# A sparse-expert and linear-attention block on one core: all engine orders planned anew, quads of a group in any order

### What is the reference?

```python
x = x + 0.5 * ffn(layernorm(x))
x = x + attn(layernorm(x))
x = x + 0.5 * ffn(layernorm(x))

def ffn(x):                       # 8 experts, 2 chosen per token, 2 shared; inner width 128 each
    shared = swiglu(x, ws_gate, ws_up, ws_down)
    scores = sigmoid(x @ gate_weight.T)
    w, idx = top_k(scores, 2)
    w = w / (w.sum(-1, keepdims=True) + 1e-20) * 2.5
    routed = sum_over_chosen(w * (silu(x @ w_gate[e].T) * (x @ w_up[e].T)) @ w_down[e].T)
    return routed + shared

def attn(x):                      # shifted mix, then a linear recurrence along T per channel
    xk, xv, xr = (x * m + shifted(x) * (1 - m) for m in (mix_k, mix_v, mix_r))
    k, v, r = xk @ Wk.T, xv @ Wv.T, xr @ Wr.T
    state[t] = k[t] * v[t] + exp(time_decay) * state[t - 1]
    out[t] = r[t] * (time_first * k[t] * v[t] + state[t])
    return (layernorm(out) * ln_g + ln_b) @ Wo.T
```

### What was edited?

All constants that shift urgencies have new values; those of `LATER` lay between -66 and 78 and now lie between -981 and 688. Seven planned durations and two landing lags differ: GpSimd's `rstd`, `route_exp`, `scatter`, `gather`, `bias` and `rstd_o` are longer, ScalarE's `evac` shorter, and the landings of `scatter` (as seen by a fetch) and `gather` later. In the plan a gather comes after the stores of all quads of its group instead of after the last quad's. In the program, what was done at quad number 0 of a group (waits for the table, the scattered rows and weights) is done at whichever quad of the group comes first, and a gather waits up to whichever comes last. `out_resid` waits for its own `bias` by that task's place in GpSimd's order. The operations of the kernel, their shapes and the buffers stay. In the diff below the long lines are cut.

```diff
--- before.py
+++ after.py
@@ -233,27 +233,27 @@
 def schedule():
     plan = Plan()
 
-    LATER = {"bias": -6.3, "bonus": -53.3, "choose": 17.5, "combine": 1.0, "downE": -14.8, "evac": 17.4, "fetchA": 2.5, "fetchB": 36.2, "gate_upE": 1.8, "gate_upS": 0.6, "gatedE": 8.2, "gatedS": 2.6, "gatherA": 3.5,
...
-    T_LATER = (-3.2, 0.2, 12.0, -1.8, 3.6, 4.1, 2.4, 5.3, 12.6, -3.2, -4.1, -4.2, -6.1, -13.4, -5.3, -22.0)
-    A_LATER = (-3.4, 0.4, -11.1, -2.1, -14.2, -14.7, -19.1, -15.8, -19.6, -17.4, -24.0, -17.7, -21.2, -21.2, -28.9, -11.5)
-    B_LATER = (7.4, 15.7, -12.7, -4.0, 9.8, 4.4, 2.8, 10.9, 23.2, 48.0, 74.2, 65.5, 17.7, 54.6, 24.9, 30.2)
-    G_LATER = (-3.0, -4.9, -0.1, 11.8, -23.7, 20.7, -21.9, 25.5)
+    LATER = {"bias": 191.4, "bonus": -251.7, "choose": 13.2, "combine": 566.4, "downE": -502.1, "evac": 18.4, "fetchA": 433.3, "fetchB": -144.7, "gate_upE": 370.8, "gate_upS": 265.2, "gatedE": -176.4, "gatedS": -412.0,
...
+    T_LATER = (-152.5, 152.3, -373.5, 146.6, 226.3, -516.5, -68.4, -182.6, 613.3, 428.2, 615.5, -102.6, -82.4, 163.3, 33.6, 513.4)
+    A_LATER = (-170.4, -1218.8, 433.0, -563.5, 79.3, -253.8, 80.7, 130.1, -391.2, 22.4, -604.4, -924.4, -76.7, -266.2, -155.6, -148.7)
+    B_LATER = (-69.8, -570.3, -265.1, 204.8, 382.6, -653.7, -415.6, -333.6, -552.5, -165.4, -424.3, -464.7, 435.8, -249.4, 713.2, -146.0)
+    G_LATER = (52.1, -231.4, 329.6, 603.0, 298.4, -50.4, 403.2, -54.3)
 
     def add(engine, name, key, us, urgency, *after, **more):
         kind = name + key[0] if name in ("gate_up", "down", "gather", "fetch", "silu", "gated", "norm", "stats") and isinstance(key[0], str) else name
         plan.add(engine, name, key, us, urgency + LATER.get(kind, 0.0), *after, **more)
 
-    PACE = 32.3
-    FIRST_A = 6.9
-    FIRST_T = 111.2
-    A_LEAD = 243.5
-    A_GAP = 25.5
-    E_LEAD = 33.4
-    B_LAG = 73.4
-    EB_LAG = 59.1
-    E_GAP = 6.2
-    EB_GAP = 8.4
-    G_LAG = 84.0
+    PACE = 28.5
+    FIRST_A = -20.7
+    FIRST_T = 136.9
+    A_LEAD = 231.6
+    A_GAP = -53.8
+    E_LEAD = 44.1
+    B_LAG = 46.9
+    EB_LAG = 194.2
+    E_GAP = 1.9
+    EB_GAP = 11.6
+    G_LAG = 49.1
     t_at = {s: FIRST_T + PACE * s + T_LATER[s] for s in range(NSEQ)}
     a_at = {s: FIRST_A + 11.0 * s if group_of("A", s) < 2 else
             t_at[MEMBERS["A", group_of("A", s)][0]] - A_LEAD + A_GAP * (s - MEMBERS["A", group_of("A", s)][0])
@@ -283,7 +283,7 @@
     def moments(n, s, at, after):
         add("dve", "stats", (n, s), 2.1, at, after + [("rstd", (n, s - 1)) if s else None],
             not_before=at - 5 if n == "1" and group_of("A", s) >= 2 else 0.0)
-        add("pool", "rstd", (n, s), 1.4, at + 2, [("stats", (n, s)), ("norm", (n, s - 1)) if s else None])
+        add("pool", "rstd", (n, s), 1.62, at + 2, [("stats", (n, s)), ("norm", (n, s - 1)) if s else None])
 
     def rows_of(f, s, n, at):
         add("act", "norm", (n, s), 2.1, at + 5, [("rstd", (n, s))])
@@ -295,7 +295,7 @@
         add("dve", "resid", (f, s), 1.32, at + 27, [("down", ("S", f, s, c)) for c in range(NSH)])
         add("pe", "router", (f, s), 0.6, at + 18, [("turn_rows", (f, s)), ("w_lo", (0, 0))])
         add("dve", "top2", (f, s), 1.55, at + 20, [("router", (f, s))])
-        add("pool", "route_exp", (f, s), 1.7, at + 21, [("top2", (f, s))])
+        add("pool", "route_exp", (f, s), 1.95, at + 21, [("top2", (f, s))])
         add("dve", "choose", (f, s), 0.95, at + 22,
             [("top2", (f, s)), ("total", (f, group_of(f, s) - 2)) if first_of(f, s) and group_of(f, s) > 1 else None])
         add("pe", "rank", (f, s), 0.4, at + 23, [("choose", (f, s))])
@@ -304,7 +304,7 @@
         add("dve", "places", (f, s), 0.92, at + 24,
             [("rank", (f, s)), ("y_places", (f, group_of(f, s) - 2)) if first_of(f, s) and group_of(f, s) > 1 else None])
         for j in range(NT):
-            add("pool", "scatter", (f, s, j), 2.3, at + 26, [("places", (f, s))], lag=2.5)
+            add("pool", "scatter", (f, s, j), 2.6, at + 26, [("places", (f, s))], lag=2.5)
 
     def chunk(what, f, a, b, at, after):
         key = (what, f, a, b)
@@ -329,17 +329,17 @@
         scattered = [("scatter", (*fs, j)) for fs in rows for j in range(NT)]
         for q in range(QUADS[f, g]):
             add("sp", "fetch", (f, g, q), 1.42 * blocks_of(f, g, q), at - 10 + gap * q,
-                [("tails", (f, g)), ("table_out", (f, g))] + scattered, lag=1.8)
+                [("tails", (f, g)), ("table_out", (f, g))] + scattered, lag=2.2)
             key = ("E", f, g, q)
             chunk(*key, at + gap * q, [("fetch", (f, g, q)), ("w_lo", (3, 0))])
-            add("act", "evac", key, 1.1, at + gap * q + 8, [("down", key)])
+            add("act", "evac", key, 1.0, at + gap * q + 8, [("down", key)])
             add("sp", "y_store", (f, g, q), 0.6, at + gap * q + 9, [("evac", key)], lag=3.6)
 
     def gathered(f, s, at):
         g = group_of(f, s)
         for h in range(PARTS):
-            add("pool", "gather", (f, s, h), 2.4, at + h,
-                [("y_store", (f, g, QUADS[f, g] - 1)), ("y_places", (f, g))], lag=2.0)
+            add("pool", "gather", (f, s, h), 2.53, at + h,
+                [("y_store", (f, g, q)) for q in range(QUADS[f, g])] + [("y_places", (f, g))], lag=3.2)
             add("dve", "combine", (f, s, h), 0.98, at + 8 + h, [("gather", (f, s, h)), ("resid", (f, s)),
                                                               ("weights", (f, s))])
 
@@ -357,7 +357,7 @@
         gathered("A", s, at - 14)
         moments("2", s, at, [("combine", ("A", s, h)) for h in range(PARTS)])
         add("act", "norm", ("2", s), 2.1, at + 5, [("rstd", ("2", s))] + [back("bonus", s, m) for m in range(KC)])
-        add("pool", "bias", (s,), 2.5, at + 8, [("norm", ("2", s)), ("o_bias_out", ())])
+        add("pool", "bias", (s,), 2.66, at + 8, [("norm", ("2", s)), ("o_bias_out", ())])
         add("pe", "turn2", (s,), 1.05, at + 7, [("norm", ("2", s))])
         for m in range(KC):
             add("act", "part", (s, m), 1.85, at + 9 + m,
@@ -375,7 +375,7 @@
             add("dve", "receive", (s, m), 0.69, at + 27 + m, [("bonus", (s, m)), ("r_proj", (s, m))])
         add("pe", "scan_turn", (s,), 1.07, at + 30, [("receive", (s, m)) for m in range(KC)])
         add("dve", "stats_o", (s,), 2.1, at + 32, [("scan_turn", (s,)), back("rstd_o", s)])
-        add("pool", "rstd_o", (s,), 1.1, at + 34, [("stats_o", (s,)), back("out_resid", s)])
+        add("pool", "rstd_o", (s,), 1.4, at + 34, [("stats_o", (s,)), back("out_resid", s)])
         add("pe", "out_proj", (s,), 3.6, at + 33, [("receive", (s, m)) for m in range(KC)] + [("o_center", ())])
         add("dve", "out_resid", (s,), 1.75, at + 37, [("rstd_o", (s,)), ("out_proj", (s,)), ("bias", (s,))])
 
@@ -491,6 +491,9 @@
     shared_no = {key: i for i, key in enumerate(shared)}
     quads = list(streams["quads"])
     quad_no = {key: n for n, key in enumerate(quads)}
+    numbers = {fg: [quad_no[(*fg, q)] for q in range(QUADS[fg])] for fg in QUADS}
+    opens_group = {min(ns) for ns in numbers.values()}
+    last_quad = {fg: max(ns) for fg, ns in numbers.items()}
 
     fetched = [sum(blocks_of(*quads[i]) for i in range(n % N_XQ, n + 1, N_XQ)) for n in range(len(quads))]
     assert quads == [key[1:] for key in chunks if key[0] == "E"]
@@ -737,7 +740,7 @@
 
             def fetch(f, g, q):
                 n = quad_no[f, g, q]
-                if q == 0:
+                if n in opens_group:
                     sp.wait_ge(table_out, val("table_out", f, g))
                     n_rows = row_no[f, MEMBERS[f, g][-1]] + 1
                     for b in range(N_ROWS):
@@ -841,7 +844,7 @@
             def gather(f, s, h):
                 n, g_no = got_by[h].index((f, s, h)), group_of(f, s)
                 pool.wait_ge(y_placed, val("y_places", f, g_no))
-                n_quads = quad_no[f, g_no, QUADS[f, g_no] - 1] + 1
+                n_quads = last_quad[f, g_no] + 1
                 for b in range(N_Y):
                     pool.wait_ge(y_stored[b], 16 * uses(n_quads, b, N_Y))
                 if n > 0:
@@ -935,7 +938,7 @@
                     pe.wait_ge(lo_done, shared_no[key] + 1)
                 else:
                     pe.wait_ge(gated_done, i + 1)
-                if what == "E" and which[1] == 0:
+                if what == "E" and quad_no[(f, *which)] in opens_group:
                     for part in (1, 2):
                         pe.wait_ge(wd_in[part], 16 * (SPLITS[part][1] - SPLITS[part][0]))
                 first = what == "E" or which[1] == 0
@@ -1481,7 +1484,7 @@
 
             def out_resid(s):
                 dve.wait_ge(rstd_done["o"], s + 1)
-                dve.wait_ge(biased, s + 1)
+                dve.wait_ge(biased, val("bias", s))
                 for j in range(NT):
                     if j % 2 == 0:
                         dve.wait_ge(out_proj_done, 2 * s + j // 2 + 1)
```

(6 more changed lines are left out.)

### Where does the old version spend its time?

The page is one execution under the profiler, slowest core; times in us unless marked ns, Lnnn a source line. Parts: engine busy times, 40 slices in busy tenths (PEclk is TensorE's granted clock), DMA queues, the critical chain, the costliest instruction groups (busy, mean ns, idle before and its releaser), DMA issues.

```text
span 1279.5 us, 23262 instructions
## 1 busy us (share of the span) xinstructions
PE 991.1 (77%) x7488; PEld 696.8 (54%) x7488; DVE 788.2 (62%) x2485; ACT 412.1 (32%) x737; POOL 695.5 (54%) x684
## 2 busy tenths in 40 slices
PE   2767986889957876989867899778787997877560
PEld 1434663565835544657755576456465675656450
DVE  5855554979655875875247697554587885324233
ACT  5332441445313532423213354112233533212110
POOL 2766445764156885274256334754667455355555
PEclk9888988999979887999878899888988999878875
DMA  8668689673266632337777535764876346679974
GB/s 241 203 182 165 131 217 201 141 177 105 66 150 140 152 99 87 79 103 188 170 166 179 132 83 106 175 188 134 208 154 164 94 92 185 163 184 246 225 194 139
DMA packets 337989, 198.58 MB, mean 155 GB/s; under 512 B 251728, under 2 KB 319952, under 8 KB 337872
## 3 DMA queue, kind: packets, MB, share of 16 engines
q1 hardware_dynamic: 312432, 129.84, 41.8%
q0 software_dynamic: 24576, 67.14, 20.6%
q10 hardware_dynamic: 864, 0.12, 0.1%
HBM read 47.05 MB, written 92.27 MB: 109 GB/s over the span
## 4 chain that ended last, share of the span: by engine, by line
PE 51%; issue 18%; DVE 11%; another core or an unknown queue 7%; POOL 6%; DMA 3%; ACT 2%; SPq 1%; ACTq 0%; POOLq 0%; DVEq 0%
PE ps L1029 11%; PE ps L962 10%; PE ps L922 5%; PE ps L924 5%; PE ps L926 5%; PE ps L1063 3%; PE ps L895 2%; PE ps L893 2%; PE ps L894 2%; POOL xsB L835 2%; DVE acc L1254 2%; PE ps L954 1%; POOL y_got L852 1%; PE ps L958 1%
## 5 line engine op out<-in xcount | busy, mean ns | idle before, releaser
L922 PE MATMUL ps<-xq,w_hi 128*128 128x128 f16 x1248 | 238.2, 231 | 45.2 <-issue 37.8
L926 PE MATMUL ps<-xq,w_lo 128*128 128x128 f16 x1248 | 239.1, 231 | 35.7 <-issue 35.6
L924 PE MATMUL ps<-xq,w_hi 128*128 128x128 f16 x1248 | 238.9, 231 | 29.5 <-issue 29.2
L1227 DVE SCALAR_TENSOR_TENSOR hid<-ps,hid 128x512 f32<-128x512 f32 x144 | 97.2, 678 | 220.2 <-remote 112.3
L962 PE MATMUL ps<-wd,hid 128*128 x624 | 175.1, 425 | 33.2 <-ACT y_sb L1146 11.2
L1129 ACT ACTIVATE hid<-ps 128x512 f32<-128x512 f32 x144 | 85.1, 591 | 328.1 <-remote 185.2
L852 POOL DMA_INDIRECT y_got<-ysB,y_pos x128 | 124.9, 975 | 99.3 <-DVE acc L1254 50.4
L835 POOL DMA_INDIRECT xsB<-rows,pos x128 | 131.6, 1028 | 79.3 <-DVE pos L1384 43.1
L835 POOL DMA_INDIRECT xsA<-rows,pos x128 | 132.1, 1032 | 74.2 <-DVE pos L1384 38.8
L1254 DVE SCALAR_TENSOR_TENSOR acc<-y_got,share,acc 128x256 f32<-128x256 f32 x256 | 127.8, 507 | 58.3 <-DMA y_got<-ysB,y_pos 31.2
L962 PEld LDWEIGHTS ps<-wd,hid 128*128 128x128 f32 x624 | 128.0, 213 | 65.4 <-issue 47.2
(11 more groups left out here) (138 smaller groups left out, 1804.4 us busy)
## 6 DMA issues: line engine op xcount, KB each, us to landing
ysA<-y_sb SPq DMA_DIRECT2D x36, 512.0 KB
ysB<-y_sb SPq DMA_DIRECT2D x36, 512.0 KB
acc<-in_x_dram SPq DMA_DIRECT2D x16, 512.0 KB
out_dram<-acc SPq DMA_DIRECT2D x16, 512.0 KB
xsA<-zeros SPq DMA_DIRECT2D x36, 128.0 KB
xsB<-zeros SPq DMA_DIRECT2D x36, 128.0 KB
acc<-in_w_chunks_dram SPq DMA_DIRECT2D x10, 256.0 KB, 4.7
xq<-xsA SPq DMA_TRANSPOSE x156
```

Of the source, the lines that this page charges most:

```text
L922: nc.tensor.matmul(half, w_hi[2 * k + b][:, cols], hi, start=(j == 0 and k == 0), stop=False, skip_group_check=True)
L924: nc.tensor.matmul(half, w_hi[2 * k + b][:, cols], lo, start=False, stop=False, skip_group_check=True)
L926: mm = nc.tensor.matmul(half, w_lo[2 * k + b][:, cols], hi, start=False, stop=(j == many - 1 and k == KC - 1), skip_group_check=True)
L1227: v.scalar_tensor_tensor(out=hid[:, i % N_HID, some], in0=ps[:, bank_of("gate_up", key, 1), some], scalar=W_UNSCALE, in1=hid[:, i % N_HID, ...
```

### How long did it take before?

| | before |
|---|---|
| median of three runs | 1133.9 us (1128.15 to 1135.17) |
| span of the profiled execution | 1279.5 us |
| TensorE busy | 991.1 us (77%), 7488 matmuls |
| VectorE busy | 788.2 us (62%) |
| GpSimd busy | 695.5 us (54%) |
| ScalarE busy | 412.1 us (32%) |
| mean granted TensorE clock | 0.891 of full speed |
| DMA | 198.58 MB, mean 155 GB/s |

### Faster or slower?

Change in run time: -3.1%.

The kernel after takes 1096.72 us (median of four runs, 1094.78 to 1096.89), the kernel before 1131.66 us in the same comparison. The ratio is 0.969, 95% interval 0.9661 to 0.972: 34.9 us, or 3.1%, faster. The forecast of 12 us had the direction and about a third of the size.

The account below looks back on a forecast made before the run. The order of the tasks was taken to bound the kernel, at start, end and thin stretches between. About 6% of TensorE's 204 us idle time gives 12 us: 1133.9 - 12 is about 1122 us, range 1095 to 1150.

Parts of the forecast that it names:

- 6% of the idle time: TensorE's idle time outside the fixed start and drain, 204 us: a new plan wins back about 6%, giving 12 us.
- GpSimd called off the chain: GpSimd, 6% of the chain that ended last, was held to be off it except where results are late.
- 55 us short: Over 128 scatters and 128 gathers on GpSimd, the old plan's durations were 38 + 17 = 55 us short.
- TensorE's busy time, put at nothing: The change was said to remove no arithmetic and no bytes; the forecast gain came from TensorE's idle time only.
- The 204 us of idle time: TensorE's idle time in the first profile outside start and drain: 288 - 32 - 52 = 204 us.
- The start and the end: TensorE's idle time in the first 60 us (32.4 us) and last 80 us (51.6 us), taken as fixed start and drain.
- The wait for turned rows: A single TensorE wait of 23.6 us, which could be gone or be made anew.
- The way to a slower kernel: Later first gathers or last expert groups lengthen the drain by half its 51.6 us idle: 1160 us; slower by over 1%, 0.25.
- The quads in any order: In the new plan a group's quads can start with any one that suits; no separate size was given.

### Why the size was wrong and the direction right

The prediction had 12 us of gain, to 1122 us; the measured gain is 34.9 us, to 1096.7 us, 1.7 us above the lower end of the stated range of 1095 to 1150 us.

**The main cause.** The gain comes from an order that was searched for with durations near those that the chip has. The new plan counts 81 us more for GpSimd than the old one, 55 of them for its scatters and gathers. Planned again with the old durations, from the new plan's start times as priorities and with its order of the expert quads, the kernel took 1123.1 us and lost 26.4 of the 34.9 us; 188 of GpSimd's 368 tasks and 500 of VectorE's 814 had moved, by two and three places on average over all. And with the new durations, but the old order of the groups and constants searched anew near the old ones, it took 1103.1 us: 78% of the gain (2.43 of 3.1%) without what looks like the great difference between the two orders.

**How it works.** Every engine carries out a fixed order. Where a gather or scatter takes longer than planned, the combine behind it waits, and with it all that VectorE was to do next for TensorE. Over the whole run VectorE waited 123.8 us at combines for gathers to land before the change and 76.8 us after it; it waited 96.0 us in the kernel with the old group order and a new search, and 129.8 us in the one planned with the old durations. From 300 to 900 us it was 52.8 us before and 19.2 us after, and TensorE's idle time there went from 76.8 to 42.4 us. Over the run TensorE's idle time fell by 29.6 us and its busy time by 7.1 us, at a granted clock of 0.98 against 0.95 in the middle. GpSimd's own durations and busy time (700.0 and 700.3 us) did not change. The link from late gathers to TensorE is read from these waits together, not from a run that changed the gathers alone.

**The step that failed: 6% of the idle time, with GpSimd called off the chain.** The prediction worked out that a scatter task takes 2.61 us where the old plan had 2.3, and that by the new plan's durations scatters and gathers were 55 us short over the run. That was right for the scatters: in the trace after, those of A come to (131.0 + 35.9) / 64 = 2.61 us. For the gathers it took the planned 2.53 us; by the 2.59 to 2.64 us that it had itself worked out, the shortage is about 67 us. It then put this shortage aside, since GpSimd had 6% of the chain that ended last and was busy for only 54%, and took "about 6%" of TensorE's idle time outside start and drain for the gain, a figure for which it had no row. By the undisturbed profiles that idle time, without the first 60 and the last 80 us, fell from 127.4 to 101.8 us: by 20%. And TensorE's busy time, put at nothing, fell by 7.1 us. Other runs show that GpSimd weighs. With its reciprocal roots replaced by products (57 us less on it) the kernel before got 14.8 us faster; the kernel after, by the same edit, 5.9 us, which is within the spread. With 148.5 us added to GpSimd, the kernel after took 1190.5 us in one run: 94 us more, while some 55 us were absorbed. An engine that is busy for six tenths of the span still set the time by where its tasks ended.

**A second weakness: the trace read.** The profiled execution had a span of 1279.5 us and 288 us of idle TensorE, against 1131.7 and 208.6 us in the profile that was taken again. Its chain had GpSimd at 6%; in the undisturbed profile of the same kernel it has 19%, and DMA 12% where 3% stood. The warning was on the page: a span 13% above the measured median. The 204 us of idle time that the prediction took its share from were 127.4 us in the undisturbed profile. That 6% of them came as near as 12 us is luck: 6% of 127.4 would have been 8 us.

**What held.** The start and the end were said to be nearly fixed, and were: TensorE's idle time was 32.7 and 30.9 us in the first 60 us (before, after), and 48.4 and 46.4 us in the last 80. In wider stretches it was 61.9 and 69.7 us in the first 300 us, 69.8 and 66.9 us from 900 us on. The wait for turned rows was said to be perhaps made anew: it grew from 32.9 to 56.1 us (both undisturbed) and 23.7 us of it in one piece stayed. The way to a slower kernel, a longer drain from the new draw of urgencies, did not happen. That urgencies differed by hundreds where they had differed by tens was no measure of the gain: constants near the old ones gave 78% of it.

**The quads in any order**, the freedom to start a group with any of its quads, did nothing: both plans take the quads of each group in rising number, so the waits stand where they stood.

**On the chip's side.** Each indirect DMA holds GpSimd for 0.98 to 1.07 us here, by the means of its groups in all runs. The Trainium skill, page "DMA: Bandwidth & Descriptors", section "Latency and other measured facts", puts about 1 us on the first byte of a DMA that GpSimd's software prepares, as emission overhead. The time for which the engine is held per DMA is of that size in these traces; when the first byte moved, no row here shows. With the gaps it is 1.3 us each, 512 times, which is why 0.3 us too little in a planned pair of them weighs so much.

**What stays open.** Durations, landing lags and the rule that a gather waits for all quads' stores were exchanged together, and on the chip the 26.4 us are not divided. In the plan's own sum, the time at which an order ends by the planned durations with no chip in it, the rule does nothing, as the quads come in rising number. The old order, 1068.5 us with all the old figures, ends at 1115.2 us with the new durations alone and at 1079.5 with the new lags alone. It is also not shown on the chip how much of the 26.4 us any disturbance of a finely searched order would cost (by the plan's sum 8 to 44 us for random errors of up to 10% in GpSimd's durations, 58 us for the old durations), nor what a new search of the constants with the old durations would have given. A search and true durations together are what was shown to gain.

The rest, some 6 us between the kernel with the old group order and the kernel after (1103.1 against 1096.7), may come from the group order or from a plan that a longer search would improve. The new plan's own sum is 1051.4 us, 45 us under the chip. The waits of TensorE for turned rows (56.1 us) and for fetched quads of B (27.7 us) are where to look: in the chain that ended last, SyncE's queue, which issues both, went from 19% before to 30% after. Nothing was tried there.

### What carries over to other kernels?

Where all engines follow fixed orders made from a list of durations, first replay the present order with the durations of a fresh trace: how much longer it ends shows what its planner did not see, and it costs no chip time. Here that was 52 us. Replayed with the new durations, the four orders end at 1120.1 (before), 1109.3 (planned with the old durations), 1062.8 (old group order, new search) and 1051.4 us (after), and the chip took 1131.7, 1123.1, 1103.1 and 1096.7 us: the same ranking, with about half the difference from first to last. A low busy share of an engine that starts transfers does not put it off the path; look at what waits for its transfers, here VectorE's combines, and price a change by that wait in the stage where TensorE idles. And before reading shares of a profile, hold its span against the measured time: if they differ by over a few per cent, take another profile.

### What did the runs show of the hardware?

Two memsets of 111 ns each ahead of a pair of indirect DMAs cost GpSimd far more than their own 56.7 us: the gaps put down to issue ahead of the DMAs grew from 151.7 to 228.6 us over 512 of them, 0.15 us each. The power on GpSimd took 1.04 to 1.18 us for 128x4 values (means of its groups over the runs) where the product took 0.25 to 0.30 us.
